# Eliminating two pivots in each round of the factorisation in a mixture-of-experts and attention kernel

**Profile.** The page is one execution under the profiler, slowest core; times in us unless marked ns, Lnnn a source line. Parts: engine busy times, 40 slices in busy tenths (PEclk is TensorE's granted clock), DMA queues, the critical chain, the costliest instruction groups (busy, mean ns, idle before and its releaser), DMA issues.

```text
span 1792.7 us, 28186 instructions
## 1 busy us (share of the span) xinstructions
PE 1638.1 (91%) x9287; PEld 968.3 (54%) x9289; DVE 1066.4 (59%) x2985; ACT 876.4 (49%) x2129; POOL 167.0 (9%) x276
## 2 busy tenths in 40 slices
PE   5879997699999999999999999999999999999997
PEld 2468885455554555554545554545455555555555
DVE  7763332566666666566666665666666656566652
ACT  2213332457373737373736373737363737373731
POOL 5024442110010001000100010001000000000000
PEclk8759998899999999999999999999999999999998
DMA  7724442120010011100100111001001010000010
GB/s 235 282 61 137 128 125 93 56 66 14 27 34 13 14 63 32 48 13 30 31 13 15 63 31 48 13 30 31 12 17 56 13 36 13 13 13 13 13 36 12
DMA packets 97978, 89.26 MB, mean 50 GB/s; under 512 B 22773, under 2 KB 83785, under 8 KB 97721
## 3 DMA queue, kind: packets, MB, share of 16 engines
q1 hardware_dynamic: 89000, 75.82, 13.2%
q0 software_dynamic: 5344, 10.72, 2.3%
q10 hardware_dynamic: 3504, 1.06, 0.2%
HBM read 67.38 MB, written 20.19 MB: 49 GB/s over the span
## 4 chain that ended last, share of the span: by engine, by line
PE 60%; ACT 13%; DVE 7%; issue 3%; DMA 0%; POOL 0%; ACTq 0%; DVEq 0%; POOLq 0%
PE pj L1633 16%; PE pj L1550 14%; PE pj L1639 8%; PE pj L1611 6%; ACT prob L1714 4%; PE sp L1587 3%; PE pj L1558 3%; PE ob L1602 3%; ACT gb L1742 2%; PE sp L1576 2%; PE pj L1540 1%; ACT L1742 1%; DVE ssum L1827 1%; DVE xc L1890 1%; ACT L1745 1%
## 5 line engine op out<-in xcount | busy, mean ns | idle before, releaser
L1550 PE MATMUL pj<-wqkv,xT 128*128 128x512 f32 x768 | 344.0, 598 | 0.6 <-ACT xT L1675 0.6
L1633 PE MATMUL pj<-xsq,w 128*128 128x512 f32 (+3 forms) x748 | 321.8, 577 | 14.5 <-ACT qkraw L1685 8.0
L1714 ACT ACTIVATE prob<-prob,nm 128x256 f32<-128x256 f32 (+1 forms) x512 | 239.2, 468 | 68.2 <-DVE nm L1850 68.1
L1550 PEld LDWEIGHTS pj<-wqkv,xT 128*128 128x128 f32 x768 | 144.9, 192 | 171.0 <-issue 171.0
L1850 DVE CUSTOM_DVE_ANT_0 prob<-sp,mask 128x256 f32<-128x256 f32 (+1 forms) x512 | 167.9, 385 | 103.8 <-issue 103.3
L1633 PEld LDWEIGHTS pj<-xsq,w 128*128 128x128 f32 (+1 forms) x748 | 135.7, 190 | 150.7 <-issue 144.7
L1587 PEld LDWEIGHTS sp<-ident,prob 128*128 128x128 f32 x896 | 106.4, 141 | 95.7 <-issue 73.7
L1602 PE MATMUL ob<-pT,vv 128*64 128x128 f32 x1792 | 124.1, 286 | 35.2 <-DVE pT L1436 21.7
L1639 PE MATMUL pj<-hid,w 128*128 128x512 f32 (+3 forms) x340 | 144.3, 580 | 1.2 <-DVE hid L1910 1.2
L1587 PE MATMUL sp<-ident,prob 128*128 128x128 f32 x896 | 125.9, 275 | 16.6 <-ACT prob L1714 16.5
L1602 PEld LDWEIGHTS ob<-pT,vv 128*64 128x64 f32 x1792 | 100.8, 141 | 71.0 <-DVE pT L1436 36.7
(11 more groups left out here) (300 smaller groups left out, 2201.2 us busy)
## 6 DMA issues: line engine op xcount, KB each, us to landing
rb<-reciprocals SPq DMA_DIRECT2D x128, 128.0 KB, 3.0
w1x<-w_folded SPq DMA_DIRECT2D x72, 128.0 KB, 2.7
slots_y<-yt SPq DMA_DIRECT2D x36, 256.0 KB, 2.3
x1tok<-in_x_dram SPq DMA_DIRECT2D x10, 512.0 KB, 4.4
w1m<-in_L_ffn_w_dram SPq DMA_DIRECT2D x8, 512.0 KB, 6.6
w2m<-in_L_ffn_w_dram SPq DMA_DIRECT2D x8, 512.0 KB, 8.9
x_after_moe<-x1tok SPq DMA_DIRECT2D x8, 512.0 KB
x1out<-x_after_moe SPq DMA_DIRECT2D x8, 512.0 KB, 3.3
```

What stands on the lines that cost most here:

```text
L1550: mm = pe.matmul(o[:, :], xs(s, c, w * P, P), wqkv[:, l, c, k * INNER:(k + 1) * INNER], start=(c == 0), stop=(c == DC - 1))
L1633: mm = pe.matmul(o[0:P if j == NJ - 1 else HJ[j], 0:tn], cols, h[:, c, t0:t1], start=(c == 0), stop=(c == DC - 1))
L1714: ins = a.activation(prob[:, g % 4, hh, 0:n], prob[:, g % 4, hh, 0:n], ACT.Exp, bias=nm[:, g % 4, hh:hh + 1], scale=-1.0, accum_out=rs[:, ...
```

**Starting point.**

| what | value |
|---|---|
| time, median of 3 (lowest to highest) | 1793.29 us (1792.22 to 1793.66) |
| the profiled execution's own time | 1794.47 us |
| its span in the profile | 1792.7 us |
| TensorE (PE) busy | 1638.1 us, 91% |
| VectorE (DVE) busy | 1066.4 us, 59% |
| ScalarE (ACT) busy | 876.4 us, 49% |
| GpSimd (POOL) busy | 167.0 us, 9% |
| chain that ended last | PE 60%, ACT 13%, DVE 7% of the span |

**Task.**

```python
# a low-rank projection of x, whose middle matrix is orthogonalised (64 x 64):
raw  = mode_to_rank                                  # 64 x 64
gram = raw.T @ raw
chol = cholesky(gram + 0.0001 * eye, lower=True)
inv_chol = solve_triangular(chol, eye, lower=True)
q   = raw @ inv_chol.T
mtr = q * sign(sum(q * raw, axis=0))
hidden = ((x @ input_basis.T * cond_256) @ mtr) * cond_64
c0 = hidden @ output_basis

# a feed-forward of 8 experts, each token through its best 2:
x = x + experts(c0, top 2 of softmax(c0 @ router_w))

# then a rotation of every token (quaternions), and two layers of attention in a window of 128 with a gated feed-forward:
x = x + two_layers(rotate(x))
```

**Modification.** A round of `eliminate` handles two pivots. Both columns are transposed at its start. The row of the second pivot is corrected by the first pivot in a tile of its own (`second`), and the second column by one more small instruction, so that the second reciprocal is taken before the rest of the block has been corrected for the first pivot. Then follow two corrections of each half. The waits are placed one by one; a round of two pivots has 13 instructions where two rounds of before have 10, and the last round, which has nothing behind it, has 4. The counts that TensorE waits for follow from that.

```diff
--- before.py
+++ after.py
@@ -358,8 +358,10 @@
             aug = sb("aug", [K, K])
             elim = sb("elim", [K, 2, Q])
             diag = sb("diag", [K, Q])
-            across = [sb(f"across{i}", [K, Q]) for i in range(2)]
-            factor = [sb(f"factor{i}", [K, 2]) for i in range(2)]
+            across = [[sb(f"across{i}{j}", [K, Q]) for j in range(2)] for i in range(2)]
+            second = [sb(f"second{i}", [K, Q]) for i in range(2)]
+            factor = [[sb(f"factor{i}{j}", [K, 2]) for j in range(2)] for i in range(2)]
+            over_pivot = sb("over_pivot", [K, 4])
             EQ = sb("EQ", [Q, Q])
             GQ = sb("GQ", [Q, Q])
             HQ = sb("HQ", [Q, Q])
@@ -488,7 +490,7 @@
             N_SMALL = 8
             N_LATE = 16
             PREP_QN = 5
-            PER = 5 * Q - 2
+            PER = 13 * (Q // 2 - 1) + 4
             AT_1 = 5 + PER
             AT_2 = AT_1 + 5
             AT_3 = AT_2 + 3 + PER
@@ -854,19 +856,49 @@
 
                     def eliminate(r):
 
-                        for k in range(Q):
-                            to = across[k % 2]
-                            by = factor[k % 2]
-                            step(v.transpose(to[r, :], elim[r, 0, k:k + 1].to_broadcast([Q, Q])))
-                            step(v.reciprocal(small[r, 0:1], to[r, k:k + 1]))
-                            step(v.tensor_scalar(by[r, :], elim[r, :, k], small[r, 0:1], -1.0, ALU.mult, ALU.mult))
-                            if k < Q - 1:
-                                v.scalar_tensor_tensor(elim[r, 0, k + 1:Q], to[r, k + 1:Q], by[r, 0:1], elim[r, 0, k + 1:Q],
-                                                       ALU.mult, ALU.add).then_inc(v_prep, 1)
-                                v.scalar_tensor_tensor(elim[r, 1, k + 1:Q], to[r, k + 1:Q], by[r, 1:2], elim[r, 1, k + 1:Q],
-                                                       ALU.mult, ALU.add).then_inc(v_prep, 1)
-                                v.wait_ge(v_prep, n[0] + 1)
-                                n[0] += 2
+                        def do(ins):
+
+                            n[0] += 1
+                            ins.then_inc(v_prep, 1)
+                            return n[0]
+
+                        def by_scalar(out_, in_, scalar, with_):
+                            return v.scalar_tensor_tensor(out_, in_, scalar, with_, ALU.mult, ALU.add)
+
+                        for k in range(0, Q, 2):
+                            side = k // 2 % 2
+                            one_, two_ = across[side]
+                            f1, f2 = factor[side]
+                            nxt = second[side]
+                            inv1, ratio, inv2 = (over_pivot[r, c:c + 1] for c in range(3))
+                            more = k + 2 < Q
+                            t1 = do(v.transpose(one_[r, :], elim[r, 0, k:k + 1].to_broadcast([Q, Q])))
+                            if more:
+                                t2 = do(v.transpose(two_[r, :], elim[r, 0, k + 1:k + 2].to_broadcast([Q, Q])))
+                            v.wait_ge(v_prep, t1)
+                            step(v.reciprocal(inv1, one_[r, k:k + 1]))
+                            if more:
+                                q1 = do(v.tensor_scalar(ratio, one_[r, k + 1:k + 2], inv1, -1.0, ALU.mult, ALU.mult))
+                            q2 = do(v.tensor_scalar(f1[r, :], elim[r, :, k], inv1, -1.0, ALU.mult, ALU.mult))
+                            if more:
+                                v.wait_ge(v_prep, q1)
+                                q3 = do(by_scalar(nxt[r, k + 1:Q], one_[r, k + 1:Q], ratio, two_[r, k + 1:Q]))
+                            v.wait_ge(v_prep, q2)
+                            q4 = do(by_scalar(elim[r, :, k + 1], f1[r, :], one_[r, k + 1:k + 2], elim[r, :, k + 1]))
+                            if more:
+                                v.wait_ge(v_prep, q3)
+                                q5 = do(v.reciprocal(inv2, nxt[r, k + 1:k + 2]))
+                                q6 = do(by_scalar(elim[r, 0, k + 2:Q], one_[r, k + 2:Q], f1[r, 0:1], elim[r, 0, k + 2:Q]))
+                                v.wait_ge(v_prep, q5)
+                                q7 = do(v.tensor_scalar(f2[r, :], elim[r, :, k + 1], inv2, -1.0, ALU.mult, ALU.mult))
+                                q8 = do(by_scalar(elim[r, 1, k + 2:Q], one_[r, k + 2:Q], f1[r, 1:2], elim[r, 1, k + 2:Q]))
+                                v.wait_ge(v_prep, q7)
+                                q9 = do(by_scalar(elim[r, 0, k + 2:Q], nxt[r, k + 2:Q], f2[r, 0:1], elim[r, 0, k + 2:Q]))
+                                v.wait_ge(v_prep, q8)
+                                do(by_scalar(elim[r, 1, k + 2:Q], nxt[r, k + 2:Q], f2[r, 1:2], elim[r, 1, k + 2:Q]))
+                                v.wait_ge(v_prep, q9)
+                            else:
+                                v.wait_ge(v_prep, q4)
 
                     lo, hi = slice(0, Q), slice(Q, K)
                     eliminate(lo)
```

**Estimate beforehand.** It took VectorE's chain of dependent small instructions to be the bound, not throughput. Two eliminations losing about 3.4 us each sum to about 6.8 us, hence 1786.5 us, likely between 1784 and 1789.7.

**Effect.** Run time stayed within half a per cent, down by 0.35%.

The changed kernel takes 1787.44 us (median of 7, 1785.39 to 1788.56) against 1793.29 us (median of 7, 1792.02 to 1794.77): a ratio of 0.9965 with a 95% interval of 0.9953 to 0.9976, so 4 to 8 us less.

A forecast was written before the change was run, and what follows sets the result against it.

The forecast's parts named there:

- What bounds the stage: Both eliminations: VectorE's chain of dependent small instructions sets the time, with TensorE idle 11.88 and 3.62 us at their ends.
- The size of a round: Two pivots in one round: 0.13 to 0.2 us less than the present 1.88 us, taken as 0.18 us.
- the first reciprocal: Step of a two-pivot round on VectorE: starts at 0.28 us, the second transpose hidden beside the first.
- the factors behind the second reciprocal: Step of a two-pivot round on VectorE: start at 1.22 us, the second reciprocal at 1.00.
- the first elimination: 15 full rounds save 2.7 us and the last 0.7, about 3.4 us, which moves TensorE's following work forward too.
- the last round: End of each elimination, four steps: about 0.9 us instead of 1.6, 0.7 us less.
- The second elimination: Second elimination on VectorE: loses about 3.4 us, the same as the first.
- The room in TensorE: End of the second elimination: its saving must stay within TensorE's idle 3.62 us, and just does.
- The strongest way to the other side: Rounds at 0.16 us an instruction, 2.08 us each: 30 lose 6 us, two last return 1.4; 1797.9 us; chance of slower 0.05.

**Why the prediction was right in its sum and off in its parts.**

The prediction said 1786.5 us, between 1784.0 and 1789.7; 1787.44 us was measured.

- **What bounds the stage.** It named VectorE's chain of dependent small instructions, with TensorE idle at the end of both eliminations. That held. The two eliminations became 3.85 and 2.71 us shorter, the experts began 6.64 us earlier (109.13 instead of 115.77 us), and the whole kernel took 5.85 us less (1787.44 instead of 1793.29).
- **The main cause.** Two pivots in a round give VectorE independent instructions to issue while a reciprocal and the factors behind it are under way. A round takes 1.67 us where two single pivots took 1.89, although it has 13 instructions instead of 10. With the same 13 instructions, but the corrections of the block for the first pivot moved ahead of the second reciprocal, a later round takes 1.90 us (1.65 in the changed kernel, 1.88 for the same two pivots before), the eliminations 30.92 and 33.93 us (before: 30.91 and 33.77), and the kernel 1793.81 us, the time before the change. So the order of the four instructions around the second reciprocal carries the whole gain; the shared transposes, the halved number of rounds and the short last round only pay for the three additional instructions.
- **The size of a round.** The prediction added the steps of a round up to 1.75 us against 1.88 for two pivots, 0.13 us less, and then took 0.18 without working that out. Measured are 1.67 instead of 1.89 us near the end and 1.81 instead of 2.00 for the widest round, 0.19 to 0.22 us saved. Two steps were mis-sized: the first reciprocal starts 0.23 us into the round, not 0.28, as it starts 0.10 us behind the second transpose; and the factors behind the second reciprocal start 0.19 us after it, not 0.22. For the first elimination the sum was 3.4 us where 3.85 was measured: 3.09 from 15 rounds (0.21 us each on average) and 0.76 from the last round (0.93 instead of 1.69 us; the forecast was 0.9 instead of 1.6). That the 0.18 lies nearer to the measured saving than the sum of its own steps is luck.
- **The second elimination.** The prediction gave it the same 3.4 us; it became 2.71 us shorter. The term was mis-sized because it left out GpSimd. Its eight products for the rotary tables run for 5.5 us beside the first rounds and stretch a correction from 0.23 to between 0.71 and 0.78 us. In the changed kernel one round took 5.42 us beside them instead of 1.78, 3.64 us more; before, three pivots took 6.07 us beside them instead of 2.98, 3.09 us more. Ahead of the products a cast on GpSimd, 1.04 us long, stretched one factors' step of the changed kernel from 0.21 to 0.80 us, until the cast ended (41.31 and 41.29 us), and its round by 0.60 us, where the cast of before stretched nothing. In these two profiled executions the products thus account for 0.55 us and the cast for 0.60, which is within rounding the 1.14 us by which the second elimination gained less than the first (2.71 against 3.85). With the products left out, and the cast in a place where it stretched nothing, the second elimination took 26.83 us instead of 31.06. Why the products cost the new order more is not shown by a run; its timeline shows seven stretched instructions with a single reciprocal among them, where before a transpose and a reciprocal stood between every three. Where the cast falls can differ: with two pivots a round in the first elimination alone it stretched a factors' step of the second to 0.78 us, though that one was the code of before. The Trainium skill, "SBUF — State Buffer", section "Who interferes with whom", says that a VectorE instruction with two SBUF inputs contends with a GpSimd instruction that reads SBUF; the trace agrees, with 0.72 us for a correction beside the products and 0.14 us, as ever, for the reciprocal between them.
- **Luck in the sum.** The first elimination gave 0.45 us more than forecast and the second 0.69 us less, so 6.56 us stand against 6.8. The two errors have different causes; that they nearly cancel is luck, and the forecast of the sum is better than its parts.
- **The room in TensorE.** It said that the second elimination could lose at most TensorE's idle 3.62 us, and that this would just do. It did: 0.87 us of idle time are left. That the limit is real was shown by leaving GpSimd's table products out: the elimination became 4.2 us shorter, the product behind it came only 0.9 us earlier, and VectorE then waited 3.36 us for TensorE. The first elimination is far from such a limit: TensorE still stands idle for 9.20 us ahead of the product that waits for it, and its work behind moves along. With two pivots a round there alone, the experts began 3.00 us earlier and the time was 1790.26 us, against 1793.40 us for the kernel before in the same series, though the interval of that comparison (0.9973 to 1.0007) does not exclude no change.
- **The strongest way to the other side.** That was a round at 0.16 us for each of its 13 instructions, 2.08 us, and 1797.9 us in all. It did not come: the mean over a round is 0.128 us (1.67 / 13). The Trainium skill, "VectorE: DVE Perf Modes", section "The DRAIN you can't avoid", states that an instruction cannot issue before the pipe is empty and, of eight copies, that a semaphore behind each costs nothing extra; it adds that a next instruction which is not held starts earlier. The trace agrees with the addition and not with the first: instructions without a wait start 0.07 to 0.14 us behind one that takes 0.14 to 0.21 us. Nor does the semaphore come free for these small instructions: with a wait behind every instruction a round took 3.07 us instead of 1.66, and the kernel 1824.89 us in its one execution, so here the measurement decides.

**What to carry to other kernels.**

Where an engine runs a chain of small dependent instructions, read two numbers from its timeline: start to start with a wait between (0.18 to 0.25 us here) and without one (0.07 to 0.14 us). Independent instructions that fit into those gaps were nearly free here: 13 instead of 10 in a round that became 0.22 us shorter. They were so only where the program order put them right behind the ones that are waited for. Then look at the engine that receives the result, and at what else runs beside: at most the next 0.87 us here can come from the second elimination, and moving GpSimd's 5.5 us of products away from it is one way to them. Anything more has to come from the first elimination, or from TensorE's own work between the two.

**What the hardware showed beyond that.**

- Beside GpSimd's products not only the corrections with two tensors slow down, but also the factors' step with one tensor and a scalar for each partition when it writes two columns (0.74 us). The one that writes a single column stayed at 0.20 us in all four rounds between 38 and 49 us, once beside the cast on GpSimd (at 40.38 us, where the one of two columns right behind it took 0.80) and once beside the products (at 42.77 us). That the number of columns decides is not shown: at 42.90 us one of two columns took 0.21 us beside the products as well.
- GpSimd's clearing of a 128x2048 tile, 1.80 us long and without an input, held a factors' step of VectorE for 1.79 us until it had ended (16.27 to 18.06 us in the run without the tables).
- The transposes and reciprocals of the eliminations kept their 0.14 to 0.20 us throughout.
